# A pooling stage beside banded attention: own rows pooled from resident tiles, all other pairs beside the first three chunks, latents' keys and values computed earlier

### What is the reference?

```
# x: (1, 16384, 1024)
q, k, v = split(x @ qkv_w + qkv_b)              # 16 heads of 64
local   = banded_attention(q, k, v)             # each row sees the 128 positions before it
pooled  = x.reshape(B, 64, 256, D).mean(axis=2) # 64 latents, each the mean of 256 rows
rk, rv  = split(pooled @ rkv_w + rkv_b)         # 4 latent heads of 64
lat_out = softmax(rq @ rk.T / 8, masked to latents of earlier 256-row chunks) @ rv
remote  = lat_out @ rout_w + rout_b
mixed   = gate * local + (1 - gate) * remote    # gate from local and remote
x = layernorm(x + mixed @ out_w + out_b)
x = layernorm(x + shared_ffn(x) + routed_ffn(x))  # 16 experts, 4 per row
```

### Which lines change?

The input `x_all` becomes `x_oth`, the 14336 rows that the core does not own, so 56 pairs (j and j + 56) are loaded instead of 64. The core's own 16 tiles are pooled from `xown`, where they lie for the projections: two steps a chunk (`pool_own`), those of chunk 0 after its query projections, those of chunk c + 1 at groups 32c + 4 and 32c + 6. GpSimd waits for them (`own_pl`) before it loads `xown` anew. Of the 56 pairs four run ahead as before and 52 are spread over groups 0 to 95; groups 96 and up have none. The pooled tile is copied at group 98 and the latents' keys and values are made at group 100 instead of 123. The latents now lie in another order, which the mask follows, and `zpool` is loaded second, ahead of the first rows.

```diff
     def gpsimd_p0(e):
         e.dma_start(out=ident[:], in_=d["ident_in"]).then_inc(s_ident, 16)
+        e.dma_start(out=zpool[:], in_=d["zpool_in"]).then_inc(s_ident, 16)
...
                     e.wait_ge(s_xfm[c % 2], 64 * ((c + 1) // 2))
+                e.wait_ge(own_pl, 2 * (c + 1))
                 e.dma_start(out=xown[:], in_=R3(d["x_own"][(c + 1) * 512:(c + 2) * 512, :])
                             ).then_inc(s_xown, 16)
             if c == 3:
                 e.wait_ge(s_xfm[1], 128)
+                e.wait_ge(own_pl, 8)
                 e.dma_start(out=rkvw, in_=R3(d["rkv_w"])).then_inc(k.s_rkvw, 16)
...
-            for j in range(0 if c == 0 else 16 * c - 8 + RN, 64 if c == 3 else 16 * c + 8 + RN):
+            for j in range(0 if c == 0 else 17 * c - 9 + RN, NP if c == 3 else 17 * c + 8 + RN):
                 if j >= RN:
                     e.wait_ge(pool_mm, j - RN + 1)
-                e.dma_start(out=ring[:, j % RN], in_=R3(d["x_all"])[:, j:j + 65:64, :]
+                e.dma_start(out=ring[:, j % RN], in_=R3(d["x_oth"])[:, j:j + NP + 1:NP, :]
                             ).then_inc(s_ring[j % RN], 16)
...
         def pool_pair(j):
             e.wait_ge(s_ring[j % RN], 16 * (j // RN + 1))
-            m0 = (j // 2) % 32
+            m0 = j // 2
             for h in range(2):
                 for b in range(2):
                     o = 64 * h + 32 * b
                     m = e.matmul(ps_pool[o:o + 32, :], zpool[:, 32 - m0:64 - m0],
-                                 ring[:, j % RN, h, b * 512:(b + 1) * 512], start=(j == 0), stop=(j == 63))
+                                 ring[:, j % RN, h, b * 512:(b + 1) * 512], start=False, stop=(j == NP - 1))
             m.then_inc(pool_mm, 1)
+
+        def pool_own(c, i):
+            if c >= 1 and i == 0:
+                e.wait_ge(s_xown, 16 * c)
+            m0 = 28 + c
+            for h in range(2):
+                for b in range(2):
+                    o = 64 * h + 32 * b
+                    m = e.matmul(ps_pool[o:o + 32, :], zpool[:, 32 - m0:64 - m0],
+                                 xown[:, 2 * h + i, b * 512:(b + 1) * 512], start=(c == 0 and i == 0), stop=False)
+            m.then_inc(own_pl, 1)
...
                 if c == 0 and j == 8:
+                    pool_own(0, 0)
+                    pool_own(0, 1)
                     e.wait_ge(s_halo, 16)
...
-        e.wait_ge(s_ident, 16)
+        e.wait_ge(s_ident, 32)
         first_turns(0, 8)
...
-            if G < 120 and G % 2 == 1:
-                pool_pair(4 + G // 2)
-            if G == 123:
+            if G < 96:
+                for j in range(4 + 52 * G // 96, 4 + 52 * (G + 1) // 96):
+                    pool_pair(j)
+            if G < 96 and G % 32 in (4, 6):
+                pool_own(G // 32 + 1, G % 32 // 2 - 2)
+            if G == 100:
                 latents()
...
-            if G == 123:
+            if G == 100:
                 n = pr_base(4)
...
-            if G == 122:
-                e.wait_ge(pool_mm, 64)
+            if G == 98:
+                e.wait_ge(pool_mm, NP)
+                e.wait_ge(own_pl, 8)
                 e.tensor_copy(out=pooledlm[:], in_=ps_pool[:]).then_inc(plm, 1)
-            if G == 123:
+            if G == 100:
                 n = pr_base(4) + 3
```

More of the change, by code:

```diff
@@ L20, in R3 @@
     return a.rearrange("(n p) m -> p n m", p=128)
-INPUTS = [("x_all", [16384, 1024]), ("x_own", [2048, 1024]),
+INPUTS = [("x_oth", [14336, 1024]), ("x_own", [2048, 1024]),
           ("x_halo", [128, 1024]), ("qkv_w", [1024, 3072]),
@@ L46 @@
 CONSTS_LATE = [("vbrep", [128, 1024]), ("rvb", [128, 256])]
-CONSTS_GE0 = [("zpool", [128, 64]), ("maskA0B", [128, 512]), ("sides", [128, 256]), ("pickA", [128, 128])]
+CONSTS_GE0 = [("maskA0B", [128, 512]), ("sides", [128, 256]), ("pickA", [128, 128])]
 class Kern:
@@ L82, in declare @@
         k.t[nm] = k.cp.enter_context(nc.sbuf_tensor(nm, shp, BF16))
-    for nm, shp, dt in [("qb8", [128, 8], F32), ("rqb8", [128, 2], F32), ("pick", [128, 128], U32),
+    for nm, shp, dt in [("zpool", [128, 64], BF16), ("qb8", [128, 8], F32), ("rqb8", [128, 2], F32), ("pick", [128, 128], U32),
                         ("pooledfm", [128, 8, 64], BF16)]:
@@ L182, in phase0 @@
     tail_cp = k.sem("tail_cp")
-    pool_mm, plm = k.sem("pool_mm"), k.sem("plm")
+    pool_mm, own_pl, plm = k.sem("pool_mm"), k.sem("own_pl"), k.sem("plm")
+    NP = 56
     sc_mm, mx, ex, nm = (k.sem(n) for n in ("sc_mm", "mx", "ex", "nm"))
@@ L1914, in make_in_maps @@
     base = {
-        "x_all": x,
         "qkv_w": f32c(inputs["L0_attn_qkv_w"]),
@@ L1953, in make_in_maps @@
         m["x_own"] = np.ascontiguousarray(x[t0:t0 + 2048])
+        m["x_oth"] = np.ascontiguousarray(np.concatenate([x[:t0], x[t0 + 2048:]], 0))
         m["x_halo"] = (np.zeros((128, 1024), np.float32) if c == 0
@@ L1960, in make_in_maps @@
             m["rowflag_in"][0, 0] = 0.0
+        others = [i for i in range(64) if not 8 * c <= i < 8 * c + 8]
+        latent = np.array([others[28 * h + i] if i < 28 else 8 * c + 2 * (i - 28) + h
+                           for h in range(2) for i in range(32)])
         lat = np.zeros((16, 64), np.float32)
@@ L1964, in make_in_maps @@
             cmax = (t0 + qt * 128) // 256
-            lat[qt] = np.where(np.arange(64) < cmax, 0.0, NEG)
+            lat[qt] = np.where(latent < cmax, 0.0, NEG)
             if cmax == 0:
```

### Where does the old version spend its time?

One profiled execution on the slowest core, in us unless ns is written; L12 is line 12 of the kernel. 1 busy time (PEld: TensorE's weight loads), 2 busy tenths in 40 slices (PEclk: granted clock), 3 DMA queues, 4 the chain that ended last, 5 costly groups with the idle time before them and its releaser, 6 DMA issues. The chain is left out here.

```text
span 1459.4 us, 23214 instructions; the slowest of 8 cores (1416.4 to 1459.4 us)
## 1 busy us (share of the span) xinstructions
PE 1133.1 (78%) x6255; PEld 506.9 (35%) x6255; DVE 744.9 (51%) x1772; ACT 555.4 (38%) x1311; POOL 278.1 (19%) x306
## 2 busy tenths in 40 slices
PE   5699899888744655958878999888999993749781
PEld 2333333333221222323333444444555542314330
DVE  4036677668853373643743565323333331248876
ACT  2326466474532333426253111234555551111211
POOL 3011111111011002120222020122222220173410
PEclk9899999999556767979898999989999998778996
DMA  9989999997729996675777999597677779799995
GB/s 148 159 117 147 113 151 125 144 140 122 115 65 195 179 184 113 153 142 122 156 169 139 165 192 145 142 308 241 235 237 237 233 199 203 259 311 321 329 316 189
DMA packets 150265, 268.50 MB, mean 184 GB/s; under 512 B 23856, under 2 KB 77872, under 8 KB 150144
## 3 DMA queue, kind: packets, MB, share of 16 engines
q0 software_dynamic: 70432, 141.26, 56.0%
q1 hardware_dynamic: 79712, 125.74, 29.0%
HBM read 275.84 MB, written 91.75 MB: 252 GB/s over the span
## 5 line engine op out<-in xcount | busy, mean ns | idle before, releaser
L1481 PE MATMUL ps<-wxs,xT 128*128 x632 | 155.7, 391 | 4.2 <-DMA wxs<-wb_sp 3.1
L1553 PE MATMUL ps<-sdw,hsr 128*128 128x512 bf16 x512 | 126.4, 407 | 39.6 <-issue 26.4
L485 ACT ACTIVATE p_b<-ps_sc,mn_sb 128x128 bf16<-128x128 f32 x256 | 91.7, 363 | 141.4 <-DVE mn_sb L566 141.0
L1326 POOL DMA_INDIRECT xr<-y1b_sp,tok x79 | 75.0, 949 | 282.7 <-PE tr L1490 211.8
L1801 DVE TENSOR_TENSOR h<-sg,ps 128x256 bf16<-128x256 bf16 x79 | 33.3, 421 | 165.8 <-ACT sg L1577 163.6
L1481 PE MATMUL ps<-wxs,hT 128*128 x316 | 86.2, 398 | 37.6 <-DVE yb L1815 32.9
L235 POOL DMA_DIRECT2D ring<-x_all x64 | 45.1, 706 | 288.8 <-PE ps_pool L283 279.8
L1828 DVE SCALAR_TENSOR_TENSOR y1r<-cg,wk,y1r 128x1024 f32<-128x1024 f32 x64 | 82.2, 1285 | 18.8 <-DMA cg<-ys_sp,slotu 13.3
L1553 PEld LDWEIGHTS ps<-sdw,hsr 128*128 128x128 bf16 x512 | 51.8, 103 | 114.6 <-issue 64.0
L736 POOL TENSOR_TENSOR xres<-xres,outbrep 128x1024 f32<-128x1024 f32 x16 | 38.0, 2374 | 266.8 <-DMA xres<-x_own 266.7
L1590 ACT COPY yb<-ps 128x512 f32<-128x512 f32 x79 | 46.3, 586 | 110.1 <-DMA ys_sp<-yb 71.3
(11 more groups left out here) (229 smaller groups left out, 1976.9 us busy)
## 6 DMA issues: line engine op xcount, KB each, us to landing
ys_sp<-yb SPq DMA_DIRECT2D x79, 512.0 KB
ring<-x_all POOLq DMA_DIRECT2D x64, 512.0 KB, 10.2
wb_sp<-wx_in POOLq DMA_DIRECT2D x16, 768.0 KB, 9.2
wxs<-wx_in POOLq DMA_DIRECT2D x12, 768.0 KB, 40.0
xres<-x_own SPq DMA_DIRECT2D x16, 512.0 KB, 8.8
y_sp<-y1f SPq DMA_DIRECT2D x16, 512.0 KB, 7.4
hsr<-hs_sp SPq DMA_DIRECT2D x16, 512.0 KB
y1r<-y_sp SPq DMA_DIRECT2D x16, 512.0 KB, 12.1
```

Source lines behind the costliest of these rows:

```text
L485: a = e.activation(out=p_b[:, G % 2, hh * 128:(hh + 1) * 128], in_=ps_sc[G % 2][:, hh * 256 + 128:hh * 256 + 256], func=AF.Exp, bias=mn_sb ...
L1326: e.indirect_dma_start(out=xr[i % 3][:], out_offset=None, in_=d["y1b_sp"], in_offset=bass.IndirectOffsetOnAxis(ap=tok[:, i:i + 1], axis=0) ...
L1481: m = e.matmul(out, x, wxs[at // 512][:, bass.DynSlice(off, 512)], start=start, stop=stop)
L1553: m = e.matmul(psd[T % 2][nh][:], hsr[:, T % 4, c, :], sdw[:, c, nh * 512:(nh + 1) * 512], start=(c == 0), stop=(c == 15))
```

### What were the times without the change?

| what | value |
|---|---|
| median of 3 runs | 1451.91 us (1443.74 to 1454.11) |
| profiled execution | 1460.97 us, span of the slowest core (2) 1459.4 us |
| spans of the eight cores | 1416.4 to 1459.4 us |
| PE busy over the span | 1133.1 us (78%) |
| DVE / ACT / POOL busy | 744.9 / 555.4 / 278.1 us |
| ring<-x_all loads | x64, 512 KB each, median 10.2 us to landing |
| ps_pool matmuls (L283) | first at 93.6 us, last at 397.7 us |
| granted TensorE clock, 300 to 320 us / 375 to 405 us | 1.00 / 0.50 |

### Faster or slower?

The edit cost 0.89% of the run time.

The changed kernel takes 1465.42 us (median of 4 runs, 1460.30 to 1469.51) against 1451.49 us (1443.74 to 1454.11) for the kernel before on the same chip: ratio 1.0089, 95% interval 1.0056 to 1.0122. That is 8 to 18 us slower. The middle of the interval is within the forecast's "within 1%", its upper end is not, and the median lies 0.4 us above the upper end of the forecast's range. In some executions of any of these kernels the cores of one die show a lower granted clock and run longer; the ratios and the profiles here leave those executions out.

What follows compares the result with a forecast made beforehand. TensorE has most of the work in the first three chunks, VectorE's and ScalarE's chain sets the last. Terms 3 + 5 + 0.5 - 3 - 1 = about +4 us, damped to +3 us, 1455 us; range 1443 to 1465 us.

Steps and rivals of the forecast that it cites:

- within 1%: Whole kernel: the forecast outcome of a time within 1% of the kernel before, chance 0.83.
- The kernel's limit in the last chunk: Last chunk: VectorE's and ScalarE's chain sets 1.80 us a group; twelve pairs leaving save about 3.0 us.
- Moving the latents: Latents' block, group 123 to 100: same 6.5 us serial chain, so 0 us, perhaps 1 us less if clock still up.
- A small load ahead of the first rows: Kernel start: one more small load before the first rows costs under 1 us, entered as 0.5 in the sum.
- TensorE's added pooling steps: First three chunks and ahead: twelve added steps at up to 0.40 us, 4.8 us at most, likely 3 us.
- The ring's waits: First three chunks: ring of four turns 8% faster; two waits grow by one pair's service, 2 to 3 us, together +5.
- The clock behind each wait: Behind the two ring waits: clock stays down for a while, named only in the slower way giving 1469 us.
- damped: Whole kernel: the sum of about +4 us is cut to +3 us because nothing later depends on it.
- The faster case: Whole kernel: waits do not grow, only the last chunk's 3 us and the latents' time are gained, 1447 us.
- strongest way to clearly slower: Two ring waits each grow 5 us or more, clock stays down behind: 1469 us; slower by over 1%, chance 0.09.

### Why the prediction had the sign right and the size too small

**Main cause.** The change packs 52 pooling pairs instead of 48 beside the first three chunks. There the ring's loads share the DMA engines with the transposes of the own rows, the ring of four runs dry more often (43 waits instead of 25 on the eight cores together), and TensorE, which takes everything in one order, stands still and then runs for a while at half clock. The place to read this is the projection stretch, from the first attention group's score product to the last projection product, as a mean of the eight cores of one profiled execution: 253.8 us before, 266.5 us after. With the denser cadence alone put into the kernel before, that kernel was 1.0080 times as long (1.0040 to 1.0120), and its stretch rose to 265.9 us; with the old cadence alone put back into the changed kernel, the stretch was 254.2 us and the kernel 1.0015 times as long as the one before (0.9969 to 1.0061). In the changed kernel, with half the bytes in every ring load the stretch was 240.4 us, and with half of the transposes of chunks 2 and 3 left out 247.7 us.

**The kernel's limit in the last chunk: right.** The forecast said that a group there is set by VectorE's and ScalarE's chain and that taking twelve pairs out saves 3.0 us, not what their loads' size suggests. The last chunk (from the last projection product to the last score product) went from 65.3 to 62.6 us, 2.7 us; with four and with eight pairs in it, it took 63.2 and 64.2 us.

**Moving the latents: right as "it costs the same".** The up to 1 us allowed for a better clock is not there: with the latents put back to group 123 the last chunk was 62.2 us against 62.6 us.

**A small load ahead of the first rows: forecast under 1 us, measured none.** The first score product starts at 94.8 us against 95.1 us.

**TensorE's added pooling steps: too large.** The forecast put 3 us. With only one of each pair's two tiles loaded in both kernels (256 KB instead of 512 KB, the same products), so that the ring hardly ever ran dry, the changed one was only 1.3 us longer in the stretch, though TensorE was busy 3.3 us longer; the rest fell into waits for ScalarE that were there anyway. The forecast's "at most" 0.40 us for one step is the price at full clock; behind a wait it was 0.62 us.

**The ring's waits: this term was mis-sized, and it is the larger part of the miss.** The forecast saw the right mechanism, a ring that must turn 8% faster against queues that already run dry, but gave it one more pair's service for two waits, 5 us. Measured, the waits rose by 9.1 us (10.3 to 19.4). By place, as a mean of the eight cores: at the start of the stretch 3.2 to 3.5 us, between 130 and 290 us, beside and behind the transposes, 7.1 to 11.9 us, and after 290 us from nothing to 4.0 us, on seven of eight cores. That last place was not in the forecast at all. It comes with the cadence: with the denser cadence alone in the kernel before it was 5.3 us. It lies behind the loads of the latents' and the router's weights, which were in the kernel before too without a wait behind them. On the slowest core of the changed kernel the router's weights, 32 KB, took 26.1 us from issue to landing, and the ring load issued behind them 27.4 us; on that of the kernel before the weights took 18.5 us. From 318 to 320 us, while TensorE waited for that ring load, the DMA engines were busy 0.20 of the time, so a plain shortage of DMA rate does not explain the end of this wait. No run leaves these two loads out, and the cause of this part stays open.

**The clock behind each wait: named only in the worst case, but part of the normal one.** Time at half clock in the stretch, worked out from the granted clock, rose from 10.8 to 20.7 us. TensorE was busy 6.2 us longer in the stretch, against 3.3 us for the same added work with half-size loads and hardly any time at half clock; the difference, 2.9 us, is my estimate of what the lower clock added. The ring's waits 9.1, the added steps 3.3 and the clock 2.9, less 2.6 us that went from TensorE's other waits, make the 12.7 us of the stretch.

**The sum and "damped".** The terms as written add up to 4.5 us, were called about +4 us, and were cut to +3 us with the reason that nothing later depends on it. That reason was unfounded. The blocks follow each other, so the attention block's end shifts everything: the last score product came 9.8 us later and the mean span is 9.0 us longer. With the measured terms, 12.7 - 0.3 - 2.7 = 9.7 us, inside the interval of 8 to 18 us for the slowest core. (The faster case, 1451.9 less 3 and less 1, is 1447.9 us and not 1447.) What happened is nearer to the case that the forecast held for its strongest way to clearly slower, each of two waits 5 us longer and the clock down behind it, 1469 us. That the result still fell at the edge of the range, and not far outside, is owed to the width of the range and not to the sum.

**Where the gain of fewer loads went.** The eight pairs no longer loaded were hidden in the last chunk, where a pair costs about 0.25 us, and the four others of that chunk were moved to where a late pair stops everything. The loads saved were not on the path; the ones moved are. The kernel before paid there already: with half-size loads its stretch was 239.1 us, 14.7 us shorter than with full ones.

### What carries over to other kernels?

Before packing hidden loads more densely, look at the smallest slack of their ring, in the stretch where other DMA traffic is heaviest, not at the mean rate: here 48 pairs already cost 14.7 us against the same kernel with half-size loads, and 52 cost 12 us more than 48. Price a wait on a pipeline's in-order engine as its length plus what the work behind it loses at the lower clock, here an estimated 2.9 us beside 9.1 us of waits. Removing traffic from a stretch that another engine bounds gives that stretch's small cost per item, here about 0.25 us a pair, and nothing of the bytes.

### What did the hardware show that I had not expected?

How strongly casting loads and DMA transposes slow each other when both are waiting. Between 130 and 190 us on one core, loads of 512 KB landed in 15.3 us (median) and transposes in 27.1 us; with loads of 256 KB at the same cadence it was 3.9 and 5.3 us. Half the load bytes gave a quarter of the latency, and TensorE's ring waits went from 10.3 to 1.0 us. With half the transposes left out and full loads in the changed kernel, the waits beside them went from 11.9 to 0.4 us. So halving either of the two is enough to take TensorE's waits beside the transposes away; with both at full size they are there. The other surprise is a load of 32 KB that took 26.1 us to land, with the DMA engines nearly idle at the end of the wait behind it.
